# Shared expert computed per pair of samples, with its weights stationary and 228 token columns moving

**Profiler page.** One profiled execution on the slowest core, in us unless ns is written; L12 is line 12 of the kernel. 1 busy time (PEld: TensorE's weight loads), 2 busy tenths in 40 slices (PEclk: granted clock), 3 DMA queues, 4 the chain that ended last, 5 costly groups with the idle time before them and its releaser, 6 DMA issues.

```text
span 631.3 us, 13372 instructions
## 1 busy us (share of the span) xinstructions
PE 586.0 (93%) x4652; PEld 518.6 (82%) x4653; DVE 330.3 (52%) x980; ACT 142.1 (23%) x332; POOL 167.6 (27%) x252
## 2 busy tenths in 40 slices
PE   4778999999999999999999568999999999999993
PEld 3557888888888888888888347999999999999992
DVE  1131558677787778777787762334233242332421
ACT  0021332333332233322332211121121111211110
POOL 0000012034142351513524450232322223223232
PEclk9975999999999999999999668999999999999998
DMA  8521001002020010201107437767667676776721
GB/s 284 148 69 43 2 13 50 13 13 61 12 60 23 19 53 17 57 19 27 44 20 211 112 121 263 239 190 232 202 195 238 183 224 206 191 239 187 215 59 19
DMA packets 40343, 72.11 MB, mean 114 GB/s; under 512 B 5368, under 2 KB 34427, under 8 KB 35580
## 3 DMA queue, kind: packets, MB, share of 16 engines
q1 hardware_dynamic: 31044, 63.50, 30.3%
q0 software_dynamic: 7744, 6.40, 7.2%
q10 hardware_dynamic: 1528, 1.86, 1.1%
HBM read 58.63 MB, written 13.08 MB: 114 GB/s over the span
## 4 chain that ended last, share of the span: by engine, by line
PE 87%; DMA 5%; DVE 4%; issue 2%; ACT 1%; POOL 1%; SPq 1%; POOLq 0%; DVEq 0%
PE ps L551 16%; PE ps L569 11%; PE ps L558 9%; PE ps L344 8%; PE ps L385 7%; PE ps L437 6%; PE ps L394 5%; PE ps L456 5%; PE ps L365 4%; PE ps L373 4%; PE ps L351 2%; PE ps L543 1%; PE ps L446 1%; DMA emb<-wt 1%; PE ps L409 1%
## 5 line engine op out<-in xcount | busy, mean ns | idle before, releaser
L1182 DVE TENSOR_SCALAR up_sb<-ps 128x768 f32<-128x768 f32 x36 | 34.5, 957 | 155.6 <-ACT silu L716 155.6
L551 PE MATMUL ps<-xT,wt 128*128 128x128 f32 x864 | 104.3, 278 | 1.8 <-ACT xT L720 1.4
L551 PEld LDWEIGHTS ps<-xT,wt 128*128 128x128 f32 x864 | 102.2, 194 | 3.6 <-ACT xT L720 2.0
L817 POOL DMA_INDIRECT acc<-yout,idx x36 | 56.2, 1560 | 178.0 <-DVE yout L1195 92.1
L569 PE MATMUL ps<-wdn,rhT 128*128 x432 | 76.3, 327 | 1.1 <-DVE yout L1195 1.1
L716 ACT ACTIVATE silu<-ps 128x768 f32<-128x768 f32 x36 | 29.2, 810 | 198.0 <-PE ps L558 198.0
L569 PEld LDWEIGHTS ps<-wdn,rhT 128*128 128x128 f32 x432 | 69.4, 190 | 1.4 <-issue 1.4
L385 PE MATMUL ps<-w13s,x2T 96*114 96x192 f32 x240 | 61.1, 349 | 0.0
L558 PE MATMUL ps<-xT,wt 64*128 64x128 f32 x864 | 57.9, 281 | 0.0
L394 PEld LDWEIGHTS ps<-va,probT 114*114 114x114 f32 x384 | 54.9, 188 | 1.3 <-issue 1.1
L437 PE MATMUL ps<-w13s,x2T 96*114 96x384 f32 (+1 forms) x136 | 55.2, 533 | 0.0
(11 more groups left out here) (159 smaller groups left out, 838.4 us busy)
## 6 DMA issues: line engine op xcount, KB each, us to landing
wt<-in_w SPq DMA_DIRECT2D x36, 1152.0 KB, 5.1
wdn<-in_w SPq DMA_DIRECT2D x8, 576.0 KB, 4.1
xs<-filler SPq DMA_DIRECT2D x8, 485.0 KB, 6.1
xin<-xs SPq DMA_DIRECT2D x37, 97.0 KB, 2.5
wt<-in_patches SPq DMA_DIRECT2D x1, 1344.0 KB, 9.6
acc<-h SPq DMA_DIRECT2D x15, 85.5 KB
wa_sb<-in_wa SPq DMA_DIRECT2D x1, 1032.0 KB
h<-in_txt SPq DMA_DIRECT2D x16, 57.8 KB
```

The costliest lines, as they stand in the source:

```text
L551: mm(gu[s][:, at:at + P], wt[:, k, up * I + m * P:up * I + (m + 1) * P], xT[s][:, up, :], start=(m == 0 or (m, up) == (2, 0)), stop=False, ...
L817: pool.indirect_dma_start(acc[:, :], bass.IndirectOffsetOnAxis(idx[s][:, 0:1], 0), yout[s][:, :], None, compute_op=ALU.add).then_inc(y_out ...
L1182: V.tensor_scalar(up_sb[:, :], gu[s][:, 0:I], -LIMIT, LIMIT, ALU.max, ALU.min).then_inc(rclip_done, 1)
```

**Starting point.**

| | before |
|---|---|
| median of 3 runs | 633.95 us (633.78 to 633.97) |
| the profiled execution | 633.13 us, span 631.3 us |
| TensorE matmuls | 586.0 us, 93% of the span |
| TensorE weight loads | 518.6 us, 82% |
| VectorE | 330.3 us, 52% |
| ScalarE | 142.1 us, 23% |
| GpSimd | 167.6 us, 27% |
| mean granted TensorE clock | 0.953 of full speed |

**Task.**

```python
h = concatenate([tokens_of_patches(x), txt], axis=1)          # (16, 114, 192)
h = h + attention(layernorm(h))                               # 12 heads of 16
f = layernorm(h).reshape(-1, 192)                             # 1824 tokens
def expert(f, w1, w2, w3):                                    # 192 -> 768 -> 192
    gate = minimum(f @ w1, 10.0)
    up = clip(f @ w3, -10.0, 10.0)
    return silu(gate) * up @ w2
scores = sqrt(softplus(f @ gate_w))                           # (1824, 8)
_, two = top_k(scores + gate_bias, 2)
weights = normalised scores of the two
h = h + expert(f, w1s, w2s, w3s) + sum over the two of weights * expert(f, w1[e], w2[e], w3[e])
```

**Change tried.** The shared expert is computed once per pair of samples, during the two steps that follow the pair. The transposed tokens of both samples lie side by side, 228 columns; the first layer has 128 columns of weights stationary and the tokens moving, so that the hidden values come out with hidden units on partitions and go into the second layer without a transposition. The 192 inputs are split into 128 (`wide`) and 64 (`rest`, gate and up in different halves of the partitions); three units of 256 hidden units each make up a pair. The logits of the routing get two matmuls of their own, the values matmul goes to another PSUM bank, `h2` has four buffers, and the loops over samples are unrolled. The shared expert of the last two samples is computed beside the end of the routing; the second layers of the routed stage and its transposes swap PSUM banks, and the routed stage's first transposition no longer waits for the shared sum.

TensorE, the core of the diff (the old `step` is in the listing above):

```diff
-            def shared_in(n, s, half, up):
...
-            def shared_turn(n, half):
...
+            def wide_in(q, u, i, up, b=4):
+                at = (2 * u + i) * P
+                mm(bank(b + up)[:, i * N2:(i + 1) * N2], w13s[:, up * I + at:up * I + at + P], x2T[q][:, up, :],
+                   start=(i == 0), stop=False, skip_group_check=True)
+            def wide_free(p, u):
+                if p + u > 0:
+                    pe.wait_ge(gs_done, UNITS * p + u)
+                    pe.wait_ge(clip_done, UNITS * p + u)
+            def wide(p, q, u, b=4):
+                for i in range(2):
+                    for up in range(2):
+                        wide_in(q, u, i, up, b)
+            def rest(q, u, b=4):
+                for i in range(2):
+                    for up in range(2):
+                        at, half = 2 * I + (2 * u + i) * P, slice((1 - up) * PP, (2 - up) * PP)
+                        last = mm(bank(b + up)[:, i * N2:(i + 1) * N2], w13s[half, at:at + P], x2T[q][half, 1 - up, :],
+                                  start=False, stop=True, skip_group_check=True)
+                last.then_inc(unit_ps, 1)
+            def shared_down(p, s, parts=range(I // P)):
...
                 for k in parts:
+                    last = mm(bank(7)[0:N, s * D:(s + 1) * D], hidT[:, k, s * N:(s + 1) * N], wdns[:, k * D:(k + 1) * D],
+                              start=(k == 0), stop=(k == I // P - 1))
+            def begin(n, s, q, ranked):
+                if q is not None:
+                    transpose_x2(n - 1, 1 - s)
                 scores(n, s, 0)
...
+                if q is not None:
+                    route(n - 1, q, 1 - s)
                 values(n, s)
+            def even(n, p, q, after, ranked):
+                begin(n, 0, q, ranked)
+                if shared:
+                    wide_free(p, 0)
+                    wide(p, q, 0)
+                scores(n, 0, 1)
+                if shared:
+                    rest(q, 0)
+                transpose_p(n, 0, 0)
                 pe.wait_ge(v_done, n + 1)
+                weigh_v(n, 0, 0)
+                transpose_p(n, 0, 1)
+                if shared:
+                    wide_free(p, 1)
+                    wide_in(q, 1, 0, 0)
+                    wide_in(q, 1, 0, 1)
+                weigh_v(n, 0, 1)
+                if after:
+                    transpose_x(n + 1, 1)
+                if shared:
+                    wide_in(q, 1, 1, 0)
+                if after:
+                    lora_down(n + 1, 1)
+                if shared:
+                    wide_in(q, 1, 1, 1)
+                transpose_o(n, 0)
+                if shared:
+                    rest(q, 1)
+                project(n, 0)
+                if after:
+                    transpose_hg(n + 1, 1)
+                    qk(n + 1, 1)
+            def odd(n, p, q, after, ranks):
+                begin(n, 1, 1 - q if shared else 0, None)
+                if shared:
+                    wide_free(p, 2)
+                    wide(p, q, 2)
+                scores(n, 1, 1)
+                if shared:
+                    rest(q, 2)
+                transpose_p(n, 1, 0)
                 pe.wait_ge(v_done, n + 1)
+                weigh_v(n, 1, 0)
+                transpose_p(n, 1, 1)
+                if shared:
+                    shared_down(p, 0, range(0, 3))
+                weigh_v(n, 1, 1)
+                if after:
+                    transpose_x(n + 1, 0)
+                if shared:
+                    shared_down(p, 0, range(3, 6))
+                if after:
+                    lora_down(n + 1, 0)
+                if shared:
+                    shared_down(p, 1, range(0, 2))
+                transpose_o(n, 1)
+                if shared:
+                    shared_down(p, 1, range(2, 4))
+                project(n, 1)
+                if after:
+                    transpose_hg(n + 1, 0)
+                if shared:
+                    shared_down(p, 1, range(4, 6))
+                if after:
+                    qk(n + 1, 0)
```

After the last step, on TensorE:

```diff
             transpose_x2(B - 1, 1)
+            route(B - 1, q, 1)
+            wide_free(p, 0)
+            wide(p, q, 0)
+            rest(q, 0)
+            rank(B // 2 - 2, 1)
+            wide(p, q, 1, 2)
+            rest(q, 1, 2)
+            wide_free(p, 1)
+            wide(p, q, 2)
+            rest(q, 2)
             rank(B // 2 - 1, 0)
+            shared_down(p, 0)
+            shared_down(p, 1)
-            pe.wait_ge(sum_done, B)
             x_transpose(0, 0, 16)
```

More of the change, by code:

```diff
@@ L45 @@
 ET = -(-B * NPATCH // P)
+N2 = 2 * N
+UNITS = 3
 GB = 2
@@ L110, in program @@
         h = [sb(f"h{s}", [N, D]) for s in range(2)]
-        h2 = [sb(f"h2{s}", [N, D]) for s in range(2)]
+        h2 = [sb(f"h2{k}", [N, D]) for k in range(4)]
         xh = [sb(f"xh{s}", [N, 2 * P]) for s in range(2)]
@@ L118, in program @@
         oT = [sb(f"oT{s}", [DC + 1, 2, N]) for s in range(2)]
-        x2T = [sb(f"x2T{s}", [DC, 2, N]) for s in range(2)]
+        x2T = [sb(f"x2T{k}", [P, 2, N2]) for k in range(2)]
         rt = sb("rt", [N, 18, GE])
@@ L134, in program @@
         meta = sb("meta", [P, LOADS, 2])
-        gbuf = [sb(f"gbuf{i}", [P, HALF]) for i in range(2)]
+        tanh_sb = sb("tanh_sb", [P, 2 * N2])
+        clip_sb = sb("clip_sb", [P, 2 * N2])
+        hidT = sb("hidT", [P, I // P, N2])
         silu_sb = [sb(f"silu{s}", [P, I]) for s in range(2)]
@@ L229, in _, with store_sum, load_next @@
             sp.wait_ge(emb_out, 32)
-            def store_sum(n, s):
+            def store_sum(n, k, s):
                 sp.wait_ge(sum_done, n + 1)
[L233 to L240, removed]
+                sp.dma_start(acc[bass.ds(n * N, N), :], h2[k][:, :]).then_inc(acc_out[s], 16)
+            def load_next(n, s):
+                sp.wait_ge(h2_done, n + 1)
+                load_h(n + 2, s)
             def load_down(e):
@@ L244, in load_down @@
                              w2[bass.ds(e, 1)].rearrange("a (k p) d -> p (a k) d", p=P)).then_inc(w_in, 16)
[L246 to L254, removed]
+            for n in range(4):
+                load_next(n, n % 2)
+                load_down(n)
+            for p in range(2, B // 2):
+                for s in range(2):
+                    store_sum(2 * p - 4 + s, 2 * (p % 2) + s, s)
+                for s in range(2):
+                    if p < B // 2 - 1:
+                        load_next(2 * p + s, s)
+                if p + 2 < E:
+                    load_down(p + 2)
             sp.wait_ge(fill_from, 1)
@@ L261, in _ @@
                              filler[:, :].unsqueeze(1).broadcast_to([P, FILL, ROW])).then_inc(fill_out, 16)
-            step(B - 1, 1, True, False)
+            for s in range(2):
+                store_sum(B - 4 + s, s, s)
             def load_tile(t, s):
@@ L375, in transpose_p, with weigh_v @@
                 last.then_inc(pT_ps, 1)
-            def weigh_v(n, s, half, shared, after=False):
-                at_head = ((0, 2, 3, 5), (0, 0, 2, 4))[half]
+            def weigh_v(n, s, half):
                 for k in range(6):
                     a = 6 * half + k
[L383 to L388, removed]
                     if k == 0:
                         pe.wait_ge(pT_done, 2 * n + half + 1)
-                        if half == 1 and after:
-                            transpose_x(n + 1, 1 - s)
                     head = NJ * (a % NG) + a // NG
@@ L454, in shared_down @@
+            def shared_down(p, s, parts=range(I // P)):
+                if parts[0] == 0:
+                    pe.wait_ge(hh_done, UNITS * p + UNITS)
+                    if s == 0 and p > 0:
+                        pe.wait_ge(sum_done, 2 * p)
                 for k in parts:
[L455 to L458, removed]
+                    last = mm(bank(7)[0:N, s * D:(s + 1) * D], hidT[:, k, s * N:(s + 1) * N], wdns[:, k * D:(k + 1) * D],
+                              start=(k == 0), stop=(k == I // P - 1))
+                if s == 1 and parts[-1] == I // P - 1:
@@ L481, in step @@
[L481 to L486, removed]
-                if after:
[L488 to L494, removed]
@@ L513, in _ @@
             qk(0, 0)
[L514 to L523, removed]
-            transpose_x2(B - 1, 1)
[L525 to L529, removed]
-            rank(B // 2 - 1, 0)
-            pe.wait_ge(act_done, 2 * B - 1)
-            pe.wait_ge(gs_done, 2 * B - 1)
-            shared_in(B - 1, 1, 1, 0)
-            shared_turn(B - 1, 0)
-            shared_in(B - 1, 1, 1, 1)
-            shared_down(B - 1, 0)
-            shared_turn(B - 1, 1)
-            shared_down(B - 1, 1)
+            for r in range(B // 2):
+                if r == 1:
+                    pe.wait_ge(w_shared, 32)
+                p, q = (r - 1, (r - 1) % 2) if r else (None, None)
+                even(2 * r, p, q, True, r - 1 if r > 1 else None)
+                odd(2 * r + 1, p, q, r < B // 2 - 1, r - 1 if 0 < r < B // 2 - 1 else None)
```

(126 more changed lines are left out.)

142 lines of the change are left out of this document (54 added, 88 removed).

**Effect.** Run time went up by 6.3%.

The changed kernel takes 676.07 us (670.24 to 683.39 in 4 runs) against 633.96 us (633.78 to 634.15): the ratio is 1.0626, interval 1.0593 to 1.066. It is 42 us slower.

A forecast was written before the change was run, and what follows sets the result against it. TensorE was taken as the bound where the change acts. Gains of 4 us over 14 steps, 4.5 us in step 1 and 1 us from unrolling, less about 3 us at the end, gave 627 us, range 616 to 639.

The forecast's parts named there:

- I price new waits at 1.8 us, leaving 0.3 us a step: In each step, new TensorE waits take 1.8 us of the 2.1 us spared; 0.3 us left, 4 us over 14 steps.
- the wait forecast before the second weighting: In a step, little work left before qk and the second weighting, counted at 0.3 us among the new waits.
- TensorE is spared 2.1 us a step: In each step, TensorE work falls by about 2.1 us, before new waits are counted.
- A unit of the new first layer: Shared expert's first layer: eight passes each of 128 and 64 rows, 2.5 us a unit, three units per pair.
- the logits: Routing logits in each step no longer ride along with other matmuls and cost 0.3 us.
- forecast to grow by 0.15 us: Weighting of the values in each step: its weight loads cost perhaps 0.15 us more.
- Step 1 loses its shared work, 4.5 us gained: Step 1 no longer computes shared-expert work, counted as 4.5 us gained.
- The end loses 3 us: End: two samples beside the routing, rank waits behind a unit, 24 second-layer passes at lower clock; about 3 us lost.
- Unrolled loops give 1 us: Loops over samples: unrolling them gains 1 us.
- The rival that was named: Steps and tail: late VectorE softmax makes new waits 2.6 us a step, tail loses 8 us; 639 us; slower given 0.23.

**Why the prediction was wrong.**

The main cause: in the changed kernel TensorE falls to half clock in most of the steps that compute the shared expert beside the attention (steps 2 to 15 of 0 to 15). In the profiled run it spends 170 us of 681.5 us there against 59 us of 631.3 us before, and these 14 steps take 308.1 us instead of 268.9 us; at full clock throughout they would add up to 269.8 us. With four useless matmuls put into one wait of each of these steps, and nothing else changed, they took 273.3 us and the kernel 648.4 us instead of 676.1 us.

The step that failed: "I price new waits at 1.8 us, leaving 0.3 us a step". It put a price on the waits as lost time only; for TensorE's clock in the steps the forecast has no term. The lost time itself was forecast well: 0.91 us before the weighting of the values, 0.48 us before the scores in odd steps, 0.34 us before the q and k matmuls in even ones, 1.45 us of idle time in a step; the wait forecast before the second weighting did not come. What it left out is what a wait and the work beside it do to TensorE's clock. The work that was moved away had kept TensorE busy on both sides of the copy that ScalarE makes of the transposed probabilities: 1.3 us of matmuls ahead of the weighting and large matmuls between its small ones. Without them there is a wait of 0.91 us and then 1.2 us of 17-column matmuls. In all eight slowed steps the granted clock falls 1.3 to 2.2 us after the end of this wait, and from there the passes take 1.7 to 1.9 times as long. Neither half does this in every case: with the same wait put into the kernel before, which keeps its large matmuls in the weighting, the clock stayed at full in all 14 steps and the kernel took 653.5 us; with useless matmuls in the weighting and the wait kept, 10 of 14 steps ran at full clock and the kernel took 664.6 us. Nor is it the only place: with the wait filled, by useless matmuls or by real ones moved there, two and four of the 14 steps still lost some clock, and in four of these six it fell 12.6 to 13.4 us into the step, where TensorE had not just waited.

The Trainium skill, TensorE: Matmul & The Clock Gate, section "A second HAM failure mode: psum-queue depth-cycling", describes a kernel whose frequent, very short idles between groups of matmuls make the clock swing between its two levels; this trace agrees as far as the swinging goes, with waits of at most 0.91 us in the steps and eight slowed steps of 14. The section "Terms" of the same page of the Trainium skill prices a lowered clock at about the time spent there times the share of the pulses held back; by that estimate the 89 us that steps 2 to 15 spent at half clock (twice the missing share of each step) cost 44.5 us, where the lengths of the steps give 38.

The other points of the forecast:

- TensorE is spared 2.1 us a step: too high. At full clock a step takes 19.4 us on the mean, of which 1.45 us are idle, against 19.36 us with next to no idle time before, so it is spared 1.4 us. A unit of the new first layer was forecast at 2.5 us and takes 2.60 us; the logits take 0.42 us, not 0.3. The largest miss is the weighting: forecast to grow by 0.15 us, its 24 passes take 2.4 us bare, where they took 1.9 us of the time with large matmuls between them. Bare, the weight loads of 12 passes alone take 1.27 of 1.34 us; threaded, the first of them start while a large matmul runs. Even at full clock, then, the change as it stands would have won nothing in the steps (269.8 against 268.9 us).
- Step 1 loses its shared work, 4.5 us gained: wrong in sign. With less to do it ran at a mean clock of 0.57 and took 24.1 us instead of 19.7 us. With 20 useless matmuls in each of steps 0 and 1, on top of those in the wait, step 1 took 21.1 us and the kernel 643.2 us.
- The end loses 3 us: too small. The stretch from the last step to the routed stage is 6.1 us longer, and the routed stage gets 1.4 us back, 4.7 us net.
- Unrolled loops give 1 us: about right. Alone they took the kernel before to 0.9976 of its time, some 1.5 us less.
- The rival that was named, new waits of 2.6 us a step because VectorE comes late with softmax, and a tail that loses 8 us, did not happen: the idle time was 1.45 us a step, and no step with shared work has TensorE waiting for the softmax. Its price was also added up too low: with the forecast's other terms these two give about 643 us, not 639. The time came out slower by a way that was not on the list.

The end, in the timeline of TensorE of the changed kernel: TensorE waits 11.21 us for the last unit's product, which VectorE does behind the routing tables, and only then starts all 24 passes of the second layer (0.27 us a pass); the clock came back to full only 4.7 us into these 6.4 us. Over the whole stretch TensorE's idle time grew from 10.6 to 15.6 us.

```profile
425.19 6.42 PE L462 MATMUL ps<-wdns,hidT 128*114 128x192 f32 x24 [11.21 <-DVE hidT L968]
...
432.29 1.94 PE L591 MATMUL ps<-xT,wt 128*128 128x128 f32 x15 [0.46 <-ACT xT L747]
```

That wait as the cause of most of the 6.1 us was read from the trace and not tried by a run of its own. What also stays open is why the clock fell in some steps and not in others of the same work, as in steps 8 and 4.

**What to carry to other kernels.**

In this kernel the work that filled a wait of TensorE held its clock as well as hiding the wait: before such filler is made smaller or moved, look at what stands in that place afterwards, and count a short wait next to a run of matmuls with few columns as a risk to everything behind it (a wait of 0.91 us before 1.2 us of 17-column matmuls here). When a change makes TensorE's busy time rise though its work fell, read the clock row first; a few useless matmuls in the suspected place tell in one run whether the clock is the cause (648.4 us), and real work that can move there does as well (646.6 us) and shortens the steps besides: with it a step at full clock took 18.98 us on the mean, against 19.36 us in the kernel before. Matmuls of few columns were cheaper among large ones than alone (1.9 against 2.4 us for 24 passes).

**What the runs showed of the hardware that was not expected.**

- Adding work to the busiest engine made the kernel faster: 56 useless matmuls in the wait gave 27.7 us, the same 56 behind the wait gave 11.5 us, and 40 more in steps 0 and 1 brought step 2 forward by 6.6 us (the kernel took 643.2 us, on another chip, instead of 648.4 us).
- Waits as short as 0.91 us, once in a step of 19 us, were enough to take part in bringing the clock down, with only 17-column matmuls next to them.
- The time of the kernel whose clock falls varies from run to run: the changed kernel spread over 13 us in 4 runs, with mean clocks of 0.875 to 0.896, where the kernel before spread over 0.4 us beside it (and over 4.8 us in 13 runs beside the experiments).
